# Thirty-two row buffers, spread padding, 79 deliveries a phase and a re-ordered last batch in an attention + mixture-of-experts layer

## Chip, cores and metric

One NeuronCore of a Trainium2 chip. The metric is the device time of one execution in microseconds (us), given as the median of several runs.

## The reference

```python
x = layernorm(x + attention(x))        # x: [8, 1024, 128] fp32, one head of width 128
# mixture of experts on the 8192 rows of x
probs = softmax(x @ Wr + br)           # 16 experts
w, idx = top_k(probs, 2);  w = w / sum(w)
h = gelu(layernorm(x @ W1[e] + b1[e]) * g1[e] + be1[e])    # for each expert e
y = h @ W2[e] + b2[e]
x = layernorm(x + w[0] * y[idx[0]] + w[1] * y[idx[1]])
```

## The kernel before

**Part one, attention and routing.** `batch(n)` of each engine runs over 8 sequences, each of 8 query tiles; step s (0 to 63) is one tile of 128 queries. The steps are software-pipelined by hand: TensorE (PE) computes scores for s+1, transposes the probabilities of s (`turn`) and multiplies them with the values of an earlier group (`weigh`). Four tiles form a chunk C (0 to 15). A chunk is finished some steps later: ScalarE (ACT) copies the weighted values (`copy_values`), PE projects them (`attend`), VectorE (DVE) adds the residual and takes mean and variance (`attention_rows`), GpSimd (POOL) computes 1/sqrt(variance) and the router's logits (`scale`, L391 to L407), ACT writes the normalised rows (`normalise`), DVE picks two experts (`pick_experts`), PE counts ranks (`rank_picks`), DVE turns ranks into row addresses (`place_rows`), POOL writes the integer addresses (`addresses`) and sends the rows out (`scatter`, L446). One indirect DMA scatters 128 rows of 528 bytes; slot s of `routed` holds the rows by their first (s = 0) or second expert (s = 1), sorted by expert, and a row also carries its address in the other slot, its token number and its two gates. B = 14 and A = 15 are the last two chunks. POOL also adds bias and input (`residual`, L414 and L418) and splits values (`low_inputs`, L424). Semaphores join the engines; each engine works off its own list in program order, so the order written there sets the order of the work.

**Between the parts.** From the last counts DVE builds a table (L1232 to L1276) of up to 80 tiles of 128 rows per slot, each tile of one expert. The end of each expert's region is padded with a block of `pad_row` (`pads`, L328 and L330), issued from SyncE (SP), eight of slot 0 from ACT.

**Part two, the experts.** `PHASE` = 20 groups of `CHUNK` = 4 tiles per slot, `GROUPS` = 40 in all. SP's queue fetches a group's rows (`rows(g)`, L346: one register load and 4 DMAs of 66 KB) into one of `ROW_BUFFERS` = 12 buffers, and waits there for the delivery of group g - 12, since a row buffer also holds the addresses of its delivery. PE transposes rows (`turn_rows`), multiplies with W1, DVE takes the variance and 1/sqrt, ACT normalises and applies gelu, PE multiplies with W2; DVE scales by the gate and adds (`take_result`, L1339). PE's list has `turn_rows(m+4)` and `first_product(m+3)` ahead of `second_product(m)`. In the first phase (groups 0 to 19) POOL delivers the result with an indirect DMA per tile (`deliver`, L486) to `partial`, at the rows' places in slot 1. In the second phase SP also fetches these partial rows (`partial_rows(g)`, L353, 4 buffers), DVE adds them, DVE and ACT make the last layer norm, and POOL delivers to `out`. Three output buffers (`OUT_BUFFERS`) tie group g to the delivery of g - 3. SP's order before the change:

```python
await_scattered(0)                       # all rows of slot 0 and its pads have landed
for g in range(ROW_BUFFERS): rows(g)     # groups 0 to 11
pads(1, range(0, E, 4))                  # 32 DMAs
for g in range(ROW_BUFFERS, PHASE): rows(g)
await_scattered(1)
for g in range(PHASE, PHASE + LEAD): rows(g)            # LEAD = 7
# all partial pads landed, deliveries 17 to 19 landed
for g in range(PHASE, GROUPS):
    partial_rows(g)
    if within(g + LEAD): rows(g + LEAD)
```

Of the kernel before, what the change touches and what calls it, by code (L numbers as in the profile page):

```python
# [11 lines left out]
ALU = mybir.AluOpType  # L12
# [3 lines left out]
P = 128  # L16
# [26 lines left out]
def post_ln_moe_layer(nc, x, w_q, b_q, w_k, b_k, w_v, b_v, w_out, b_out,  # L43
# [21 lines left out]
    ROW_BUFFERS, OUT_BUFFERS, PARTIAL_BUFFERS = 12, 3, 4  # L65
    PLACE, TOKEN, GATE = D, D + 1, D + 2
    assert CHUNK * PHASE <= P and 2 * E <= P and PHASE > ROW_BUFFERS

    with ExitStack() as ctx, ExitStack() as late:
# [190 lines left out]

        def within(g):
            return 0 <= g < GROUPS
# [11 lines left out]
        def await_delivery(engine, g):  # L274
            engine.wait_ge(delivered[g % OUT_BUFFERS], 16 * CHUNK * (g // OUT_BUFFERS + 1))
# [14 lines left out]
        def _(sp):  # L290
# [69 lines left out]
            LEAD = 7  # L360
            await_scattered(0)
            for g in range(ROW_BUFFERS):
                rows(g)
            pads(1, range(0, E, 4))
            for g in range(ROW_BUFFERS, PHASE):
                rows(g)
            await_scattered(1)
            for g in range(PHASE, PHASE + LEAD):
                rows(g)
# [3 lines left out]
            for g in range(PHASE, GROUPS):  # L373
                partial_rows(g)
                if within(g + LEAD):
                    rows(g + LEAD)
# [5 lines left out]
        def _(pool):  # L382
# [8 lines left out]
            def scale(C):  # L391
# [5 lines left out]
                pool.tensor_tensor(shift[:, c, :], minus_mean[:, c, :], rstd[:, c, :], ALU.mult).then_inc(rstd_ready, 1)  # L397

# [54 lines left out]
            for C in range(B):  # L453
                if C % 2 == 0:
                    low_inputs(C // 2 + 1)
                scale(C)
                if C:
# [4 lines left out]
                residual(C + 2)  # L462
            scatter(B - 2, 1, range(0, 1))
            scale(B)
            addresses(B - 1)
            scatter(B - 1, 0)
            scale(A)
            addresses(B)
            scatter(B, 0)
            addresses(A)  # L470
            scatter(A, 0)
            scatter(B - 2, 1, range(1, CHUNK))
# [3 lines left out]
            def deliver(g):  # L476
# [7 lines left out]
                for t in range(CHUNK):  # L484
# [10 lines left out]
        def _(pe):  # L495
# [161 lines left out]
            def batch(n):  # L657
                projecting = n + 1 < NB
                for j in range(TILES):
# [6 lines left out]
                    if projecting:  # L666
                        project_step(n + 1, j, C)
                    turn(s)
# [27 lines left out]
            attend(B, 0)  # L696
            attend(B, 1)
            weigh(A, 0)
            weigh(A, 1)
            rank_picks(B - 1)  # L700
# [99 lines left out]
        def _(act):  # L800
# [66 lines left out]
            def batch(n):  # L867
                projecting = n + 1 < NB
                for j in range(TILES):
                    s = TILES * n + j  # L870
                    if projecting and j in PROJECTION_AT:
                        project(n + 1, PROJECTION_AT[j])
                    take_turned(s)
# [4 lines left out]
                    route_step(s // CHUNK, j % CHUNK)  # L878
# [103 lines left out]
        def _(dve):  # L982
# [106 lines left out]

            def pick_experts(C):  # L1090
                dve.wait_ge(logits_ready, 2 * C + 2)
# [78 lines left out]
            def batch(n):  # L1170
                projecting = n + 1 < NB
                for j in range(TILES):
# [3 lines left out]
                    if projecting and j in PROJECTION_AT:  # L1176
                        project(n + 1, PROJECTION_AT[j])
                    low_turned(s)
# [40 lines left out]
            attention_rows(B, 0)  # L1219
            attention_rows(B, 1)  # L1220
            place_rows(B - 1)
# [279 lines left out]
```

## Time and profile before

| what | value |
|---|---|
| runs of the kernel before | 590.73, 589.00, 589.81 us; median 589.81 |
| the profiled execution, own time | 588.84 us |
| its span (first to last instruction) | 587.0 us |
| TensorE clock granted, mean | 0.932 of 2.4 GHz |
| part one (first step to the last scatter of slot 0) | 0 to about 333 us |
| first phase of part two, first to last delivery issued | 354.3 to 460.6 us |
| second phase, first to last delivery issued | 475.4 to 581.5 us |

Times in the rows are microseconds from the start of the span. `L446` is a line of the kernel, an engine's name with a q (SPq, POOLq) is its queue of instructions, `x4` says that a row merges four instructions, and in brackets stands how long the engine was idle before and what ended that. "issue" means that the profile shows nothing that the engine waited for.

### The profile page before, as it was taken

To read this page: it belongs to the slowest core of one execution; us is meant where nothing else is said; L and a number is where in the kernel's file an instruction comes from. 1 tells how busy PE (TensorE), PEld (TensorE's weight loads), DVE (VectorE), ACT (ScalarE), POOL (GpSimd) and SP (SyncE) were. 2 spreads that over 40 slices of the span, in tenths; PEclk is the share of its full clock that TensorE was granted. 3 is DMA by queue.
4 is the path that set the end of the run, shared out by engine and by line. 5 is a ranking of instruction groups with operands and counts; after the bars stand their busy time and mean duration, and the time that the engine had idled before them with its cause. 6 is when DMAs were issued, how large, how long until landed. Compare 5 with 4: busy or idle time off the path is not lost.

```text
span 587.0 us, 12439 instructions
## 1 busy us (share of the span) xinstructions
PE 499.6 (85%) x3019; PEld 388.7 (66%) x3019; DVE 432.7 (74%) x2069; ACT 357.8 (61%) x868; POOL 354.9 (60%) x450
## 2 busy tenths in 40 slices
PE   8999999999999999999984579959998368888740
PEld 5877777777777778777763257747876256666530
DVE  5879788778887788888876357747877188888970
ACT  3757987567665766657652046646776257877740
POOL 1011157576566665766777776775777347767775
PEclk9999999999999999999997699989999769898855
DMA  5900000011001100010000565555431145555310
GB/s 171 276 12 1 1 18 30 29 37 33 20 24 39 38 25 23 29 39 32 29 29 29 138 150 141 152 149 139 110 95 52 41 127 148 139 147 144 107 45 0
DMA packets 54677, 43.85 MB, mean 75 GB/s; under 512 B 10825, under 2 KB 48409, under 8 KB 54608
## 3 DMA queue, kind: packets, MB, share of 16 engines
q1 hardware_dynamic: 44240, 25.44, 16.8%
q0 software_dynamic: 9216, 17.07, 8.9%
q10 hardware_dynamic: 1152, 0.54, 0.4%
q8 instruction: 28, 0.46, 0.3%
q14 instruction: 41, 0.34, 0.2%
HBM read 22.73 MB, written 22.35 MB: 77 GB/s over the span
## 4 chain that ended last, share of the span: by engine, by line
PE 52%; DVE 12%; SPq 11%; issue 10%; POOL 8%; DMA 3%; ACT 3%; POOLq 0%; ACTq 0%; DVEq 0%
PE value_sum L599 9%; PE turned L579 9%; POOL partial_rows L486 5%; SPq L346 5%; PE scores L499 5%; PE scores L501 4%; PE scores L500 4%; SPq L353 4%; PE work L608 2%; PE value_sum L501 2%; PE value_sum L499 2%; PE value_sum L500 2%; SPq L338 2%; DVE raw_max L1053 2%; DVE row_out L1339 2%
## 5 line engine op out<-in xcount | busy, mean ns | idle before, releaser
L446 POOL DMA_INDIRECT routed_rows<-x,place x128 | 125.7, 982 | 46.8 <-issue 33.7
L486 POOL DMA_INDIRECT out_dram<-row_out,row_in x80 | 78.7, 984 | 42.2 <-issue 25.1
L486 POOL DMA_INDIRECT partial_rows<-row_out,row_in x80 | 78.8, 984 | 31.0 <-issue 22.5
L1053 DVE TENSOR_REDUCE raw_max<-scores 128x1 f32<-128x1024 f32 x64 | 78.2, 1221 | 15.5 <-PE scores L501 14.9
L943 ACT ACTIVATE actT<-turned,g_cols 128x128 f32<-128x128 f32 x160 | 60.4, 457 | 41.6 <-PE turned L755 41.6
L825 ACT ACTIVATE probs<-scores,minus_max 128x1024 f32<-128x1024 f32 x64 | 72.1, 1127 | 9.6 <-DVE minus_max L1055 9.6
L579 PE MATMUL turned<-ident,probs 128*128 128x128 f32 x512 | 67.1, 274 | 2.7 <-ACT probs L825 2.5
L836 ACT COPY pT<-turned 128x512 f32<-128x512 f32 x64 | 37.4, 585 | 45.0 <-PE turned L579 45.0
L579 PEld LDWEIGHTS turned<-ident,probs 128*128 128x128 f32 x512 | 58.2, 141 | 10.0 <-ACT probs L825 5.1
L599 PE MATMUL value_sum<-pT,x_tok 128*128 128x512 f32 x128 | 60.2, 594 | 0.0
L499 PE MATMUL scores<-xT_hi,qT_hi 128*128 128x512 f32 x128 | 55.3, 432 | 0.2 <-DVE xT_lo L1005 0.2
L1043 DVE TENSOR_TENSOR pT_lo<-turned,pT 128x512 fp32r<-128x512 f32 x64 | 44.1, 690 | 14.3 <-ACT pT L836 13.8
L1331 DVE BATCH_NORM_STATS2 row_stats<-scores 128x6 f32<-128x128 f32 x160 | 43.8, 289 | 14.5 <-PE scores L740 13.5
L933 ACT ACTIVATE normed<-scores,row_rstd 128x128 f32<-128x128 f32 x160 | 45.5, 370 | 10.1 <-DVE row_rstd L1320 8.3
L501 PE MATMUL scores<-xT_hi,qT_lo 128*128 128x512 f32 x128 | 50.5, 395 | 0.0
L500 PE MATMUL scores<-xT_lo,qT_hi 128*128 128x512 f32 x128 | 50.2, 392 | 0.0
L740 PE MATMUL scores<-weights,inT 128*128 x320 | 49.3, 300 | 0.0
L755 PE MATMUL turned<-ident,normed 128*128 128x128 f32 x160 | 27.0, 294 | 20.5 <-ACT normed L933 20.5
L740 PEld LDWEIGHTS scores<-weights,inT 128*128 128x128 f32 x320 | 41.4, 202 | 3.4 <-issue 0.8
L953 ACT ACTIVATE row_out<-total_row,row_rstd 128x128 f32<-128x128 f32 x80 | 25.6, 398 | 23.7 <-DVE row_rstd L1320 23.5
L394 POOL TENSOR_TENSOR rstd<-var,minus_half 128x4 f32<-128x4 f32 x16 | 16.7, 1042 | 38.2 <-DVE minus_mean L1087 38.0
L836 ACT CAST pT<-turned 128x512 fp32r<-128x512 f32 x64 | 38.2, 597 | 0.0
(225 smaller groups left out, 1145.1 us busy)
## 6 DMA issues: line engine op xcount, KB each, us to landing
row_in<-routed_rows SPq DMA_DIRECT2D x160, 66.0 KB
partial_in<-partial_rows SPq DMA_DIRECT2D x80, 64.0 KB
x_tok<-in_L_attn_x_dram SPq DMA_DIRECT2D x8, 512.0 KB, 4.6
routed_rows<-x,place POOLq DMA_INDIRECT x128, 2.4
routed_rows<-pad_row SPq DMA_DIRECT2D x24, 66.0 KB
partial_rows<-row_out,row_in POOLq DMA_INDIRECT x80
out_dram<-row_out,row_in POOLq DMA_INDIRECT x80
partial_rows<-pad_row SPq DMA_DIRECT2D x16, 64.0 KB
```

The source lines that it names most:

```text
L446: pool.indirect_dma_start(routed[s], bass.IndirectOffsetOnAxis(ap=place[rows_buffer(C)][:, t, s:s + 1], axis=0), x1[rows_buffer(C)][:, t, ...
L486: pool.indirect_dma_start(target, bass.IndirectOffsetOnAxis(ap=index, axis=0), row_out[g % OUT_BUFFERS][:, t, :], None, bounds_check=size ...
L499: pe.matmul(dst, a_hi, b_hi, start=start, stop=False)
L500: pe.matmul(dst, a_hi, b_lo, start=False, stop=False)
L501: return pe.matmul(dst, a_lo, b_hi, start=False, stop=stop)
L579: mm = pe.transpose(turned[:, h, t * P:(t + 1) * P], probs[s % 2][:, k * P:(k + 1) * P], ident[:])
L599: mm = pe.matmul(value_sum[:], x_tok[n][:, k, :], pT[c][h][:, i, :], **ends)
L740: mm = pe.matmul(dst[:, t * H:(t + 1) * H], operand[:, t * P:(t + 1) * P], weights[:, i, bass.ds(experts[t], 1), :], start=False, stop=(t ...
L825: act.activation(probs[s % 2][:], scores[s % 2][:].rearrange("p a b -> p (a b)"), ACT.Exp, bias=minus_max[:, s % 2:s % 2 + 1], accum_out=t ...
L836: act.copy(pT[c][h][:, :, r * P:(r + 1) * P], turned[:, h, :].rearrange("p (k q) -> p k q", k=KH))\
L943: a = act.activation(actT[g % 2][:, cols], turned[:, g % 2, cols], ACT.Gelu, bias=g_cols[:, 1, bass.ds(experts[t], 1)], scale=g_cols[:, 0, ...
L1053: then(dve.tensor_reduce(raw_max[:, b:b + 1], scores[b][:], AX.XY, ALU.max, negate=True))
```

## The change

Part two:

- `ROW_BUFFERS` 12 becomes 32. Groups 20 to 31 then wait for no delivery, and 32 to 39 for that of group g - 32.
- SP issues the rows of groups 0 to 8, then after each of 8, 9, 10 and 11 the pads of four experts (8 DMAs), then rows 12 to 19, waits for slot 1, and issues **all** rows 20 to 39 ahead of the first `partial_rows`. The twenty `partial_rows` follow with nothing between them.
- The last group of each phase delivers 3 tiles rather than 4. A slot has at most 64 + 15 = 79 tiles that hold rows, so tile 80 is always padding.

Part one, last batch only:

- PE: in step 63 `weigh(14, 3)` comes ahead of `turn(63)`; `rank_picks(13)` comes between `attend(14, 0)` and `attend(14, 1)` rather than inside `weigh(15)`.
- ACT: step 62 leaves `normalise(13)` out; step 63 is `copy_values(14)`, `take_turned(63)`, `normalise(13)`.
- DVE: step 63 is `pick_experts(13)`, then `low_turned(63)`; `place_rows(13)` comes ahead of `attention_rows(14, 1)`. For chunks 14 and 15 DVE computes the logits itself (`weigh_logits`, two operations), and POOL's `scale` returns ahead of them.
- POOL: `residual(15)` moves ahead of the addresses of chunk 12; the order after that is written out anew.

```diff
-    ROW_BUFFERS, OUT_BUFFERS, PARTIAL_BUFFERS = 12, 3, 4
+    ROW_BUFFERS, OUT_BUFFERS, PARTIAL_BUFFERS = 32, 3, 4
...
+        def delivered_tiles(g):
+            return CHUNK - 1 if g % PHASE == PHASE - 1 else CHUNK
...
-            engine.wait_ge(delivered[g % OUT_BUFFERS], 16 * CHUNK * (g // OUT_BUFFERS + 1))
+            engine.wait_ge(delivered[g % OUT_BUFFERS],
+                           16 * sum(delivered_tiles(i) for i in range(g % OUT_BUFFERS, g + 1, OUT_BUFFERS)))
...
-            LEAD = 7
+            FIRST = 8
             await_scattered(0)
-            for g in range(ROW_BUFFERS):
+            for g in range(FIRST):
                 rows(g)
-            pads(1, range(0, E, 4))
-            for g in range(ROW_BUFFERS, PHASE):
+            for g in range(FIRST, PHASE):
                 rows(g)
+                if 4 * (g - FIRST) < E:
+                    pads(1, [4 * (g - FIRST)])
             await_scattered(1)
-            for g in range(PHASE, PHASE + LEAD):
+            for g in range(PHASE, GROUPS):
                 rows(g)
...
             for g in range(PHASE, GROUPS):
                 partial_rows(g)
-                if within(g + LEAD):
-                    rows(g + LEAD)
...
                 pool.tensor_tensor(shift[:, c, :], minus_mean[:, c, :], rstd[:, c, :], ALU.mult).then_inc(rstd_ready, 1)
+                if C >= B:
+                    return
...
                 scale(C)
+                if C == B - 1:
+                    residual(A)
                 if C:
                     addresses(C - 1)
                     scatter(C - 1, 0)
                 if 1 <= C < B - 1:
                     scatter(C - 1, 1)
-                residual(C + 2)
+                if C < B - 1:
+                    residual(C + 2)
+
+            addresses(B - 1)
+            scale(B)
+            scatter(B - 1, 0, range(0, 3))
+            scale(A)
+            scatter(B - 1, 0, range(3, CHUNK))
+            addresses(B)
             scatter(B - 2, 1, range(0, 1))
-            scale(B)
-            addresses(B - 1)
-            scatter(B - 1, 0)
-            scale(A)
-            addresses(B)
             scatter(B, 0)
             addresses(A)
+            scatter(B - 2, 1, range(1, 2))
             scatter(A, 0)
-            scatter(B - 2, 1, range(1, CHUNK))
+            scatter(B - 2, 1, range(2, CHUNK))
...
-                for t in range(CHUNK):
+                for t in range(delivered_tiles(g)):
...
+                    if s + 1 == NB * TILES:
+                        weigh(C - 1, r)
+                        turn(s)
+                        continue
...
             attend(B, 0)
+            rank_picks(B - 1)
             attend(B, 1)
             weigh(A, 0)
             weigh(A, 1)
-            rank_picks(B - 1)
...
+                    if s + 1 == NB * TILES:
+                        copy_values(B)
+                        take_turned(s)
+                        normalise(B - 1)
+                        continue
...
+                    if s + 2 < NB * TILES:
+                        route_step(s // CHUNK, j % CHUNK)
...
+            def weigh_logits(C):
+                c = C % 2
+                dve.wait_ge(rstd_ready, 2 * C + 1)
+                dve.wait_ge(mask_ready, C)
+                dve.tensor_tensor(logits[:, :, 0:E], summed[:, :, D:DE], ..., ALU.mult).then_inc(logits_ready, 1)
+                dve.wait_ge(logits_ready, 2 * C + 1)
+                dve.tensor_tensor(logits[:, :, 0:E], logits[:, :, 0:E], ..., ALU.add).then_inc(logits_ready, 1)
+
             def pick_experts(C):
+                if C >= B:
+                    weigh_logits(C)
...
+                    if s + 1 == NB * TILES:
+                        pick_experts(B - 1)
+                        low_turned(s)
+                        continue
...
             attention_rows(B, 0)
+            place_rows(B - 1)
             attention_rows(B, 1)
-            place_rows(B - 1)
```

## Rows read from the trace of the kernel before

**Rows 1.** The page: busy time and share of each engine.
```profile
PE 499.6 (85%) x3019; PEld 388.7 (66%) x3019; DVE 432.7 (74%) x2069; ACT 357.8 (61%) x868; POOL 354.9 (60%) x450
```

**Rows 2.** Timeline of POOL, deliveries of both phases (start, us, what, idle before).
```profile
354.30 1.00 POOL L486 DMA_INDIRECT partial_rows<-row_out,row_in  x1 [2.46 <-DVE row_out L1339]
...
400.03 0.98 POOL L486 DMA_INDIRECT partial_rows<-row_out,row_in  x1 [4.55 <-DVE row_out L1339]
...
460.62 0.98 POOL L486 DMA_INDIRECT partial_rows<-row_out,row_in  x1 [0.30 <-issue]
475.40 0.98 POOL L486 DMA_INDIRECT out_dram<-row_out,row_in  x1 [13.80 <-ACT row_out L953]
...
522.21 0.98 POOL L486 DMA_INDIRECT out_dram<-row_out,row_in  x1 [2.18 <-issue]
...
581.50 0.98 POOL L486 DMA_INDIRECT out_dram<-row_out,row_in  x1 [0.30 <-issue]
```

**Rows 3.** Timeline of SP's queue, part two.
```profile
334.72 32.74 SPq L346 DMA_DIRECT2D row_in<-routed_rows  x48
...
388.24 20.48 SPq L346 DMA_DIRECT2D row_in<-routed_rows  x32
...
463.38 1.88 SPq L353 DMA_DIRECT2D partial_in<-partial_rows  x4
465.89 1.88 SPq L346 DMA_DIRECT2D row_in<-routed_rows  x4
468.40 1.88 SPq L353 DMA_DIRECT2D partial_in<-partial_rows  x4
...
533.40 18.61 SPq L353 DMA_DIRECT2D partial_in<-partial_rows  x28
```

**Rows 4.** Timeline of PE, the transposes of group 12.
```profile
391.89 1.12 PE L731 MATMUL scores<-ident,row_in 128*128 128x128 f32 x4 [5.83 <-DMA row_in<-routed_rows]
```

**Rows 5.** The chain of waits at the end of the first phase.
```profile
460.62 2.11 DMA partial_rows<-row_out,row_in
```

**Rows 6.** Timelines of DVE and ACT, start of the second phase.
```profile
466.85 1.12 DVE L1339 SCALAR_TENSOR_TENSOR total_row<-value_sum,row_in,partial_in 128x128 f32<-128x128 f32 x4 [13.53 <-DMA partial_in<-partial_rows]
...
471.87 0.35 DVE L1339 SCALAR_TENSOR_TENSOR total_row<-work,row_in,partial_in 128x128 f32<-128x128 f32 x1 [0.61 <-DMA partial_in<-partial_rows]
...
473.33 1.28 ACT L953 ACTIVATE row_out<-total_row,row_rstd 128x128 f32<-128x128 f32 x4 [14.44 <-DVE row_rstd L1320]
```

**Rows 7.** Waits between 463 and 540 us (total us, times, longest).
```profile
DVE total_row L1339 <- DMA partial_in<-partial_rows: 22.8, 13, 13.5
```

**Rows 8.** Timeline of POOL in the last batch.
```profile
301.79 0.19 POOL L438 CAST place<-place_f 128x8 uint32<-128x8 f32 x1 [1.12 <-DVE place_f L1131]
...
307.92 1.28 POOL L414 TENSOR_TENSOR x_res<-x_tok,bvo_bc 128x512 f32<-128x512 f32 x1
309.14 0.33 POOL L418 TENSOR_TENSOR x_res<-xw,bvo_bc 128x64 f32<-128x64 f32 x1
...
311.92 0.29 POOL L400 TENSOR_TENSOR logits<-summed,rstd 128x64 f32<-128x64 f32 x1
312.30 0.32 POOL L404 TENSOR_TENSOR logits<-logits,br_bc 128x64 f32<-128x64 f32 x1
...
313.78 1.08 POOL L446 DMA_INDIRECT routed_rows<-x,place  x1 [0.79 <-POOL x L439]
```

**Rows 9.** Timelines of PE and DVE in the last batch.
```profile
305.58 3.60 PE L599 MATMUL value_sum<-pT,x_tok 128*128 128x512 f32 x8
...
314.60 1.19 DVE L1072 SCALAR_TENSOR_TENSOR summed<-scores,inv_total,x_res 128x144 f32<-128x144 f32 x4 [0.41 <-DVE inv_total L1064]
```

**Rows 10.** Timeline of DVE, two operations that run beside POOL's L414 and L418.
```profile
308.46 0.77 DVE L1085 TENSOR_SCALAR var<-mean_var 128x4 f32<-128x4 f32 x1
309.35 0.15 DVE L1112 TENSOR_TENSOR gate_sum<-expd 128x4 f32<-128x4 f32 x1
```

**Rows 11.** Engines by stretch: busy us of PE, PEld, DVE, ACT, POOL, granted clock, DMA share, GB/s.
```profile
391.00:397.00 6.00, 5.11 (x24) 4.16 (x25) 0.00 (x0) 1.63 (x5) 3.56 (x4) 0.50 0.56 149
```

More of the change, by code:

```diff
@@ L64, in post_ln_moe_layer @@
     GROUPS = 2 * PHASE
-    ROW_BUFFERS, OUT_BUFFERS, PARTIAL_BUFFERS = 12, 3, 4
+    ROW_BUFFERS, OUT_BUFFERS, PARTIAL_BUFFERS = 32, 3, 4
     PLACE, TOKEN, GATE = D, D + 1, D + 2
-    assert CHUNK * PHASE <= P and 2 * E <= P and PHASE > ROW_BUFFERS
+    assert CHUNK * PHASE <= P and 2 * E <= P and GROUPS > ROW_BUFFERS > PHASE
     with ExitStack() as ctx, ExitStack() as late:
@@ L877, in batch @@
                         high_inputs(n + 1)
-                    route_step(s // CHUNK, j % CHUNK)
+                    if s + 2 < NB * TILES:
+                        route_step(s // CHUNK, j % CHUNK)
                     if n == 1:
@@ L1088, in attention_rows @@
                     .then_inc(var_ready, 1)
+            def weigh_logits(C):
+                c = C % 2
+                dve.wait_ge(rstd_ready, 2 * C + 1)
+                dve.wait_ge(mask_ready, C)
+                dve.tensor_tensor(logits[:, :, 0:E], summed[:, :, D:DE],
+                                  rstd[:, c, :].rearrange("p (t a) -> p t a", a=1).to_broadcast([P, CHUNK, E]),
+                                  ALU.mult).then_inc(logits_ready, 1)
+                dve.wait_ge(logits_ready, 2 * C + 1)
+                dve.tensor_tensor(logits[:, :, 0:E], logits[:, :, 0:E],
+                                  br_bc[:].rearrange("p (a e) -> p a e", a=1).to_broadcast([P, CHUNK, E]),
+                                  ALU.add).then_inc(logits_ready, 1)
             def pick_experts(C):
+                if C >= B:
+                    weigh_logits(C)
                 dve.wait_ge(logits_ready, 2 * C + 2)
```

## The prediction

> **What bounds the kernel now.** I read the shares first [rows 1]. PE is the busiest, but a share is a mean over two unlike parts, so I went on to the timelines, and only to the parts that the change touches: the last batch (from about 300 us) and part two.
>
> Part two is POOL's. Its deliveries stand in a file with a fixed pitch: from 400.03 to 460.62 us there are 48 of them, (460.62 - 400.03) / 47 = 1.289 us each, with 0.98 us of work and 0.30 of issue [rows 2]. A group of four costs 5.16 us whatever the other engines do. From 522.21 to 581.50 the pitch is the same: 59.29 / 46 = 1.289. Three things interrupt this file, and they are what the change can win:
>
> - A stop of 4.55 us at 400.03, ahead of group 8 [rows 2]. PE had waited 5.83 us for the rows of group 12 [rows 4], which SP began to issue only at 388.24, behind 32 pads [rows 3]; `second_product(8)` stands behind `turn_rows(12)` in PE's list. After that idle time the granted clock is 0.50 for the next 6 us, the 1.2 GHz level [rows 11].
> - The joint between the phases, 460.62 to 475.40. The last delivery takes 2.11 us to land [rows 5], SP issues the first partial rows at 463.38 [rows 3], DVE adds them at 466.85, those of the next group at 471.87, and the first output is scaled at 473.33 [rows 6].
> - Gaps early in the second phase. From 475.40 to 522.21 are 33 pitches, 42.5 us, but 46.8 have passed: 4.3 us lost. 2.18 - 0.30 = 1.9 of them are one stop that the profile puts down to nothing [rows 2]; the other 2.4 are waits. DVE waits for partial rows 13 times there [rows 7], since SP issues a partial group (2.51 us) and a row group (2.51 us) in turn [rows 3], 5.02 at best, and with its own small stops 70.0 / 13 = 5.39 us (463.38 to 533.40, 13 pairs). SP is slower than POOL's 5.16 until 533.
>
> **The last batch.** What sets the end here is the last scatter of slot 0, since SP's first row fetch (334.72 [rows 3]) waits for it. POOL's list from 300.5 us:
> - Removed: the two logit operations of chunks 14 and 15, 311.92 to 312.62 with the gap between them [rows 8], 0.7 each: -1.4.
> - `residual(15)` fills the 1.12 us that POOL waited for the addresses of chunk 12 [rows 8]: -1.1.
> - Each `scatter` right behind `addresses` begins 0.79 us later, one behind other work 0.30 [rows 2, 8]. Three such places now have a scale or a scatter of chunk 12 between them: -1.5.
> - One more scatter of chunk 12 stands ahead of the last of slot 0 (two, where there was one): +1.3.
> - A new wait: POOL reaches `scale(15)` after three scatters of chunk 13, at about 313.8, and DVE's variance of chunk 15 comes at 315.4. I get that by following PE: `weigh(14, 3)` no longer waits behind `turn(63)`, so `weigh(15)` starts near 304.1 rather than 305.58 and `attention_rows(15)` near 312.65 rather than 314.60 [rows 9]. Behind the waiting POOL stand eleven scatters that SP waits for: +1.6.
>
> Sum -1.1; followed step by step with all waits it is -1.4. I take **-1.3**. DVE's two operations for the logits cost it about 0.5 us a chunk in place of a wait for POOL: nothing, as long as `scale(15)` is later than they are. The table of tiles is ready some 3 us earlier and wins nothing, as SP waits for the scatters. Slot 1's scatters, 14 behind the last of slot 0 rather than 15, end before the first delivery and cost nothing.
>
> What speaks against this part is the pair of engines that share a port. DVE's variance of chunk 14 took 0.77 us in place of 0.17 at other chunks and ended when POOL's `residual` did (308.46 + 0.77 = 309.23; 307.92 + 1.28 = 309.20) [rows 8, 10]; moving the residual removes that. But it now runs at 300.5 beside `place_rows(12)`. The only two-input operation that the rows show beside such work, at 309.35 with L418 at 309.14 to 309.47, took its usual 0.15 us [rows 8, 10], so I let it pass free. If it blocks, DVE loses up to 1.2 us there, `weigh(15)` and the variance of 15 come 1.2 later, and the part is worth -0.1. The Trainium skill, "SBUF — State Buffer", section "SBUF: two separate sides", says that the port pair is an exclusive lock, and counts a VectorE operation with two SBUF inputs against a GpSimd operation that reads SBUF among those that fully block. By it the end of this part would be the -0.1; the row of 0.77 agrees with the lock, that of 0.15 does not. Bounds of the part: -0.1 and -2.5 (no wait at `scale(15)`).
>
> **The stop at group 8.** Rows of group 12 are issued behind the same 12 groups and 32 pads as before, only in another order. So 388.24 becomes 386.9, and the stop stays as long, 4.55 us. Groups 9 to 11 are now later; by the pitches group 11 lands near 381, about when PE wants it, and costs at most 1 us of PE, hidden behind the stop. If the wait for the table leaves PE cold at the start, that too (up to 3 us) ends in the stop. Bounds: 0 and -2 (a shorter wait that leaves the clock up). I take 0.
>
> **The joint.** By POOL: group 8 at 398.7, then 47 deliveries, the last begun at 398.7 + 46 x 1.289 = 458.0, landed at 460.1, SP's registers loaded at 460.7: -2.7 against 463.38. By SP: it now has 28 groups of rows (12 to 39) between 386.9 and the first partial rows, where it had 15. Unhindered groups took 21.2 / 8 = 2.65 us with loads (388.24 on) and 33.4 / 12 = 2.79 (334.72 on) [rows 3]; the floor is 2.51. With 2.70: 386.9 + 75.6 = 462.5. SP is the later, so **-0.9**. Bounds: -2.7, and +2 at 2.8 with the tail's worst case.
>
> The second group's partial rows are issued 2.5 us earlier (nothing between them), so the wait of 0.61 at 471.87 goes [rows 6]: **-0.6**. DVE's own work from 466.85 on stays.
>
> **The second phase.** SP has only partial rows, 2.6 us a group (18.61 us for 28 DMAs) [rows 3], so POOL runs at its pitch. Of the 2.4 us of waits I keep 0.4 for the cold first group: **-2.0**. The unexplained stop of 1.9 stays, having no cause that the change touches. Bounds 0 (ACT, whose work per group leaves POOL little slack, takes SP's place) and -4.3.
>
> **79 deliveries.** In the first phase it is already in the joint, hidden behind SP. In the second it ends the file: **-1.3**.
>
> **Sum.** -0.9 - 0.6 - 2.0 - 1.3 = -4.8 us. The profiled execution took 588.84 us (span 587.0), so 584.0; it lies 0.97 below the median of the runs, 589.81, and against that I expect **585.0**. 0.3% of that, 1.8 us, is about what a measurement of this kernel can tell from no change.
>
> **Rivals.**
> 1. *POOL keeps the joint and the stop shrinks.* SP issues at 2.55 a group, PE waits less for group 12, the unexplained stop is chance: -2.7 - 1 - 0.6 - 3 - 1.3 = -8.6, 581.2. For it: eight groups at 2.65 in a row. Against: SP stops somewhere in each long stretch.
> 2. *The fetches were never in the way.* If ACT, not SP, spaces the second phase and the tail is eaten by the port, and its cold start takes the 0.6 too, what is left is the 1.3 of the 79th delivery and 0 to 0.5 at the joint: 588.0 to 588.5, within 0.3%. For it: with SP done at 533 the pitch is POOL's, but so it is from 522 on, while SP still alternates.
> 3. *Slower: the partial rows queue behind all row fetches.* Place: SP's queue at the joint. Each 0.1 us a group costs 2.8 us there. The other terms are worth 3.9, so the change is lost when the first partial rows come after 463.38 + 3.9 = 467.3, that is above 2.87 us a group, and it is slower by 1.8 above 2.94. At 3.05 the time is about 592. For it: groups 0 to 11 took 2.79, with the scatters beside them, and now deliveries run beside all 28. Against: so they did beside the eight at 2.65.
> 4. *The last delivery of a phase carries rows, or the buffers are waited for after all.* The count of tiles excludes the first; groups 32 to 39 wait for deliveries 0 to 7, done by 395. Nothing to price.
>
> **Chances.** Forecast 0.60 (582.5 to 587.5), rival 1 0.16, rival 2 0.15, rival 3 0.09, of which some 0.03 lies within 0.3%. So faster by over 0.3% (below 588.0) 0.78, within it 0.15, slower 0.07. The range takes in the forecast, most of rivals 1 and 2: 581.0 to 588.5.
>
> **What the next profile would show.** Right: `row_in` fetches in one unbroken run from about 387 to 462, then 20 partial groups at 2.6 us; DVE hardly waits for `partial_in` after the first; POOL's deliveries at 1.289 from about 473 on; PE still waits near 386 to 390 for `row_in`. Wrong: a first partial fetch after 466; the stop at group 8 gone, or moved to groups 9 to 11; a DVE operation of over 0.5 us in `place_rows(12)`; gaps in POOL's second file ended by ACT's `row_out`.

## The result, and the profile after

| | before | changed |
|---|---|---|
| Median, first comparison | 589.96 us (589.0 to 590.73) | 584.93 us (584.07 to 585.75) |
| Ratio of the medians | | 0.9915, interval 0.9891 to 0.9939 |
| Repeat on a second chip | 588.42 | 584.73, ratio 0.9945, interval 0.9913 to 0.9976 |
| Repeat on a third chip | 588.68 | 585.66, ratio 0.9948, interval 0.993 to 0.9966 |
| Profiled execution, its span | 588.84, 587.0 | 584.19, 582.4 |

The kernel is faster, by 5.0 us in the first comparison and by 3.7 and 3.0 in the repeats, against 4.8 forecast. One run of the kernel before on the second chip was in a slower state (959.63 us); it stands in the median of 588.42 and not in the ratio, and without it the 3.7 is 3.5. The total hides one step that missed and one that came out near nothing, so it is taken apart below.

The page of the changed kernel, busy time and share by engine, beside [rows 1]:
```profile
PE 505.5 (87%) x3019; PEld 394.1 (68%) x3019; DVE 435.8 (75%) x2073; ACT 356.2 (61%) x868; POOL 351.2 (60%) x444
```
The timeline of POOL, both phases, beside [rows 2]:
```profile
358.37 0.99 POOL L499 DMA_INDIRECT partial_rows<-row_out,row_in  x1 [6.52 <-DVE row_out L1381]
...
399.99 0.98 POOL L499 DMA_INDIRECT partial_rows<-row_out,row_in  x1 [0.44 <-issue]
...
459.20 0.98 POOL L499 DMA_INDIRECT partial_rows<-row_out,row_in  x1 [0.31 <-issue]
474.54 0.98 POOL L499 DMA_INDIRECT out_dram<-row_out,row_in  x1 [14.36 <-ACT row_out L977]
...
576.93 0.98 POOL L499 DMA_INDIRECT out_dram<-row_out,row_in  x1 [0.30 <-issue]
```
The timeline of SP's queue, part two, beside [rows 3]:
```profile
336.03 23.30 SPq L351 DMA_DIRECT2D row_in<-routed_rows  x36
...
388.03 74.39 SPq L351 DMA_DIRECT2D row_in<-routed_rows  x112
463.18 82.30 SPq L358 DMA_DIRECT2D partial_in<-partial_rows  x80
```
POOL has 6 instructions fewer: four logit operations and two deliveries. Read the other two views from the end. Here the last output comes 581.50 - 576.93 = 4.57 us earlier. From the first output to the last it took 106.10 us before and takes 102.39: one delivery of 1.29 less, and 2.42 of gaps less. The first output comes 0.86 earlier, and only 0.20 of that is at the joint (SP's first partial rows at 463.18 instead of 463.38). So the gain lies behind the joint. Ahead of it two things happened that were not forecast: SP's first row fetch is 1.31 us later, not earlier (336.03 against 334.72), and the first delivery is 4.07 later while group 8 leaves at the same time, with its stop gone.

A part of the 1.31 is chance. DVE's first reduction of step 63 starts at 298.51 in the trace of before and at 299.53 in this one, an offset that is there at the first step already, ahead of all that the change touches. Over all traces that start lies between 298.1 and 299.7. So the last batch is compared **from that start**: 334.72 - 298.51 = 36.21 us before, 336.03 - 299.53 = 36.50 now. The last batch became 0.3 us longer; -1.3 was forecast. The other two traces of the changed kernel, shown below, have 36.51.

The timeline of DVE in the last batch of the changed kernel, and those of POOL beside [rows 8], of the same stretch and of `scale(15)`:
```profile
301.65 1.22 DVE L1150 TENSOR_TENSOR gate_sum<-expd 128x4 f32<-128x4 f32 x1
```
```profile
301.56 1.29 POOL L421 TENSOR_TENSOR x_res<-x_tok,bvo_bc 128x512 f32<-128x512 f32 x1
302.81 0.31 POOL L425 TENSOR_TENSOR x_res<-xw,bvo_bc 128x64 f32<-128x64 f32 x1
303.88 0.19 POOL L445 CAST place<-place_f 128x8 uint32<-128x8 f32 x1 [0.67 <-DVE place_f L1169]
...
317.70 1.09 POOL L399 TENSOR_TENSOR rstd<-var,minus_half 128x4 f32<-128x4 f32 x1 [2.02 <-DVE minus_mean L1111]
```
This is the sign that the prediction gave for the port: an operation of 0.15 us [rows 10] in `place_rows(12)` takes 1.22, and ends (302.87) when POOL's 1.29 us of `residual(15)` do (302.85). The two repeats have 1.22 and 1.23 there. Further on POOL waits 2.02 us at `scale(15)`.

The timelines of PE at groups 0 and 12 (the second beside [rows 4]), and the engines by stretch, with the columns of [rows 11]. Of the stretches, the first is of the kernel before, the others are of the changed one:
```profile
340.03 1.09 PE L749 MATMUL scores<-ident,row_in 128*128 128x128 f32 x4 [4.60 <-DMA row_in<-routed_rows]
...
391.86 0.66 PE L749 MATMUL scores<-ident,row_in 128*128 128x128 f32 x4 [1.62 <-DMA row_in<-routed_rows]
```
```profile
338.00:345.00 7.00, 5.80 (x41) 4.28 (x41) 2.87 (x18) 1.17 (x2) 5.34 (x6) 1.00 0.59 141
```
```profile
338.00:345.00 7.00, 4.97 (x21) 3.88 (x22) 0.27 (x2) 0.58 (x1) 5.32 (x6) 0.51 0.65 158
345.00:352.00 7.00, 7.00 (x29) 4.68 (x28) 5.79 (x37) 2.56 (x7) 5.33 (x6) 0.52 0.75 163
...
391.00:397.00 6.00, 5.04 (x26) 4.18 (x27) 2.36 (x20) 2.57 (x8) 4.76 (x5) 0.64 0.58 140
```
The table of tiles is ready early, so PE's warming products run out and it idles for 4.60 us before its first rows. The granted clock then is 0.51 and 0.52, the 1.2 GHz level, for 14 us; in the kernel before it was 1.00 in 338 to 345. From the first row fetch to the first delivery it takes 22.34 us instead of 19.58. POOL's file thus starts late, and from 358.37 on 32 deliveries at 1.289 end at 399.62: group 8 leaves at 399.99 because of the late start, no longer because of the wait for group 12, which is 1.62 us. In this trace one delay has replaced the other.

The timeline of DVE and the waits between 463 and 540 us, beside [rows 6, 7]:
```profile
466.65 1.13 DVE L1381 SCALAR_TENSOR_TENSOR total_row<-value_sum,row_in,partial_in 128x128 f32<-128x128 f32 x4 [10.88 <-DMA partial_in<-partial_rows]
...
471.01 0.35 DVE L1381 SCALAR_TENSOR_TENSOR total_row<-work,row_in,partial_in 128x128 f32<-128x128 f32 x1
```
```profile
DVE total_row L1381 <- DMA partial_in<-partial_rows: 10.9, 1, 10.9
```
DVE waited for partial rows 13 times there; now once, at the joint. The partial fetches themselves take 82.30 / 20 = 4.1 us a group and not the forecast 2.6, since SP waits 13 times, 27.7 us in all, for DVE to free one of the four partial buffers; at POOL's 5.16 a group that costs nothing.

### The profile page after: what moved, and what is told of

The parts are those of the page before. It is cut to its first block, busy times and chain, and to the rows that moved or that the text cites. A ratio compares the mean times of both kernels' runs of the same rounds, so it can differ in the third digit from the quotient of the medians.

```text
span 582.4 us, 12438 instructions
## 1 busy us (share of the span) xinstructions
PE 505.5 (87%) x3019; PEld 394.1 (68%) x3019; DVE 435.8 (75%) x2073; ACT 356.2 (61%) x868; POOL 351.2 (60%) x444
## 4 chain that ended last, share of the span: by engine, by line
PE 55%; DVE 9%; issue 9%; ACT 9%; SPq 8%; POOL 5%; DMA 2%; ACTq 1%; POOLq 0%; DVEq 0%
PE value_sum L612 10%; PE turned L592 9%; PE scores L512 5%; PE scores L514 4%; PE scores L513 4%; SPq L351 4%; ACT row_out L977 3%; ACT normed L957 3%; PE turned L773 3%; POOL partial_rows L499 2%; PE work L621 2%; PE value_sum L514 2%; PE value_sum L512 2%; PE value_sum L513 2%; PE scores L758 2%
## 5 line engine op out<-in xcount | busy, mean ns | idle before, releaser
L499 POOL DMA_INDIRECT partial_rows<-row_out,row_in x79 | 77.6, 982 | 30.7 <-issue 22.7
L758 PE MATMUL scores<-weights,inT 128*128 x320 | 50.9, 307 | 0.0
L758 PEld LDWEIGHTS scores<-weights,inT 128*128 128x128 f32 x320 | 42.8, 208 | 3.5 <-issue 0.6
L773 PE MATMUL turned<-ident,normed 128*128 128x128 f32 x160 | 27.7, 300 | 18.0 <-ACT normed L957 17.0
```

The source lines that it names most:

```text
L499: pool.indirect_dma_start(target, bass.IndirectOffsetOnAxis(ap=index, axis=0), row_out[g % OUT_BUFFERS][:, t, :], None, bounds_check=size ...
L758: mm = pe.matmul(dst[:, t * H:(t + 1) * H], operand[:, t * P:(t + 1) * P], weights[:, i, bass.ds(experts[t], 1), :], start=False, stop=(t ...
```

## The experiments

After the first comparison my theory was: part two brings all of it, by the second phase and the 79th delivery; the last batch brings nothing, since `residual(15)` locks DVE out. The rival was that the last batch helps as forecast and the clock of PE eats it. The kernels are told in three groups, each of one chip. Times of a group stand beside its own runs of the kernel before: 588.25 us, 588.42 and 588.68.

### The two halves, the lock, the 79th delivery

**Part two's changes on the old last batch.**
```diff
 (the kernel before)
-    ROW_BUFFERS, OUT_BUFFERS, PARTIAL_BUFFERS = 12, 3, 4
+    ROW_BUFFERS, OUT_BUFFERS, PARTIAL_BUFFERS = 32, 3, 4
...
+            return CHUNK - 1 if g % PHASE == PHASE - 1 else CHUNK
...
-            LEAD = 7
+            FIRST = 8
```


> The kernel before with the changes of part two alone (32 row buffers, spread pads, rows ahead of partial rows, 79 deliveries); the last batch as before. Theory: the last batch's new order brought nothing, since POOL's residual(15) held up an operation of DVE by 1.1 us, so this one is as fast as the changed kernel, within 0.5 us: 5 to 5.5 us below the kernel before. PE is at 2.4 GHz when the first rows arrive (granted clock 1.0 from 338 to 345), and the stop of POOL at group 8 is back with 3 to 4.5 us, at no cost to the end. Rival: the new order brings the 1.3 us that was forecast, and this one is 1.3 slower than the changed kernel, some 3.7 us below the kernel before.

Measured: 585.86 us, ratio 0.9955 (0.9937 to 0.9974). Its first row fetch comes 36.20 us behind the start of step 63, as in the kernel before, and the changed kernel has 36.50 to 36.51 in its three traces. The gain is that of the whole change in the repeats, so the new last batch brings nothing that can be measured. Three parts of the expectation missed. The gain is 2.6 us by the ratio and not 5 to 5.5. The granted clock of 338 to 345 us is 0.76 and not 1.0. And the stop at group 8 did not come back (group 8 leaves at 397.98 with only the usual 0.30 ahead of it): with the pads spread, PE waits 1.60 us at 384.40 for the rows of group 11, and POOL stops for 1.31 us ahead of group 7.

The timelines of POOL and of SP's queue in this kernel, at the joint:
```profile
457.28 0.98 POOL L491 DMA_INDIRECT partial_rows<-row_out,row_in  x1 [0.30 <-issue]
475.08 0.98 POOL L491 DMA_INDIRECT out_dram<-row_out,row_in  x1 [16.82 <-ACT row_out L958]
```
```profile
463.80 5.91 SPq L358 DMA_DIRECT2D partial_in<-partial_rows  x10
```
POOL's last delivery starts 1.92 us earlier than in the changed kernel and wins nothing: SP is still busy with row fetches until just before 463.80. At the joint SP is the later, by 6.5 - 2.76 = 3.8 us (2.76 is the delay from POOL's last delivery to the partial fetch in [rows 2, 3], 460.62 to 463.38).

**The new last batch alone.**
```diff
-    ROW_BUFFERS, OUT_BUFFERS, PARTIAL_BUFFERS = 32, 3, 4
+    ROW_BUFFERS, OUT_BUFFERS, PARTIAL_BUFFERS = 12, 3, 4
...
-            return CHUNK - 1 if g % PHASE == PHASE - 1 else CHUNK
+            return CHUNK
...
-            FIRST = 8
+            LEAD = 7
```


> The changed kernel with part two as before; only the last batch's new order is left. Theory: the first row fetch comes within 0.5 us of where it came before, and the time is within 0.5 us of the kernel before; PE is cold (granted clock near 0.5) when the first rows arrive, the first delivery is 3 us late, and the stop at group 8 is shorter by as much. Rival 1: 1.3 us faster than before. Rival 2: the cold start is paid in full, and it is 3 us slower.

Measured: 588.85 us, 1.0013 (0.9993 to 1.0033): no difference, as expected. The first delivery is 2.97 us later, also as expected. Gaps of the second phase 4.95 us (4.27 in [rows 2]), first output to last 106.78. It has SP's old list, and still no stop at group 8. So the old list alone does not make the stop of [rows 2]; that POOL must also start early enough to meet it is my reading of the two traces.

**`residual(15)` behind one scatter of chunk 14.**
```diff
-                if C == B - 1:
-                    residual(A)
...
-            scatter(B - 1, 0, range(0, 3))
+            scatter(B - 1, 0, range(0, 1))
+            residual(A)
+            scatter(B - 1, 0, range(1, 3))
```


> The changed kernel with residual(15) moved between the first and the second scatter of chunk 13, where POOL idled later on. Theory (shared port): DVE's first two-input operation in place_rows(12) is back from 1.22 to 0.15 us, everything of the last batch comes about 1 us earlier, and so does the end, since SP's queue sets the time from the first row fetch to the joint: 1.0 us below the changed kernel. Rival 1 (the 1.22 us was no lock but chance): it stays near 1.2 and the time is unchanged. Rival 2: the operation is short again, but scale(15) waits as long and the first row fetch stays where it was.

Measured: 585.11 us, 0.9948 (0.9927 to 0.9968), first row fetch 36.46 us behind step 63, as unmoved: the expected 1.0 us did not come. DVE's timeline and POOL's say why:
```profile
301.77 0.15 DVE L1150 TENSOR_TENSOR gate_sum<-expd 128x4 f32<-128x4 f32 x1
...
312.80 1.68 DVE L1136 TENSOR_TENSOR shifted<-logits 128x72 f32<-128x72 f32 x1
```
```profile
313.11 1.28 POOL L421 TENSOR_TENSOR x_res<-x_tok,bvo_bc 128x512 f32<-128x512 f32 x1
314.32 0.32 POOL L425 TENSOR_TENSOR x_res<-xw,bvo_bc 128x64 f32<-128x64 f32 x1
```
The operation that had taken 1.22 us is back at 0.15, which shows that the residual held it. But the same pair of POOL operations now holds another DVE operation with two inputs from SBUF, in `pick_experts(14)`: 1.68 us, where the changed kernel has 0.21. The lock was moved, not removed. In this trace POOL stops for 1.67 us ahead of group 8 although its first delivery is as late as 358.50 us, so a late start does not always swallow the stop; the kernel with fewer rows ahead, below, stops there for 2.65 us behind a start at 355.39.

**80 deliveries in both phases.**
```diff
-            return CHUNK - 1 if g % PHASE == PHASE - 1 else CHUNK
+            return CHUNK
```


> The changed kernel with 80 deliveries in each phase again. Theory: the first phase ends in SP's queue, so its 80th delivery is hidden; only that of the second phase counts: 1.3 us above the changed kernel, and the first partial fetch is not later by more than 0.5 us. Rival (POOL sets both phases): 2.6 us above it, with the first partial fetch 1.3 later.

Measured: 586.91 us, 0.998 (0.996 to 0.9999), 0.0035 above the changed kernel's ratio in its first repeat: 2.1 us, and the two intervals together leave some 2.2 us, which can't tell one delivery from two. The trace can. POOL's last delivery of phase one starts at 459.09 and SP's partial rows at 463.94, 4.85 later, where 2.76 would do, so the 80th of that phase is hidden behind SP. The other stands at the end of the file and costs its 1.29.

### Without the lock, and with POOL as the bound of the joint

The repeat of the changed kernel:

> The changed kernel once more, unaltered, so that the experiments have it on their own chip. It was 0.9915 of the kernel before on another chip. Theory: the gain is spaced as its first trace has it, so 4.5 to 5.5 us below the kernel before here too. Rival: with the last batch undone the gain was 2.6 us on the first chip of the experiments, so the gain is about 3 us there, and the first comparison with four runs a side was lucky.

584.73 us, 0.9945, which is nearer to the rival's 3 us than to the 4.5 to 5.5 that I expected. In this trace the phase-two gaps are 0.71 us, and the first partial fetch is 165.93 us behind step 63 (164.87 before).

**`residual(15)` earlier, between scatters of chunk 12.**
```diff
-                if C == B - 1:
-                    residual(A)
...
-                    scatter(C - 1, 0)
+                    if C == B - 1:
+                        scatter(C - 1, 0, range(0, 1))
+                        residual(A)
+                        scatter(C - 1, 0, range(1, CHUNK))
+                    else:
+                        scatter(C - 1, 0)
```


> The changed kernel with residual(15) between the first and the second scatter of chunk 12, where DVE has no two-input operation from SBUF to do. The first attempt put it beside pick_experts(14), and there DVE's L1136 took 1.68 us in place of 0.21. Theory: no operation of DVE from 301 to 320 us takes over 0.7 us but attention_rows' and the statistics'; attention_rows(15) comes 0.9 us earlier, so do scale(15) and the first row fetch (35.6 us after the reduction of step 63, in place of 36.5), and the end: 0.9 us below the changed kernel. Rival: POOL itself, 0.75 us later at scale(14) than with the residual in its idle time, gives the gain back: first row fetch at 36.3 or later.

Measured: 583.12 us, 0.9915 (0.9882 to 0.9947). No DVE operation is held here, and the three timelines (DVE, POOL, SP's queue) read:
```profile
301.30 0.15 DVE L1153 TENSOR_TENSOR gate_sum<-expd 128x4 f32<-128x4 f32 x1
```
```profile
304.69 1.28 POOL L421 TENSOR_TENSOR x_res<-x_tok,bvo_bc 128x512 f32<-128x512 f32 x1
305.92 0.32 POOL L425 TENSOR_TENSOR x_res<-xw,bvo_bc 128x64 f32<-128x64 f32 x1
...
316.35 1.09 POOL L399 TENSOR_TENSOR rstd<-var,minus_half 128x4 f32<-128x4 f32 x1 [0.62 <-DVE minus_mean L1114]
```
```profile
334.69 23.27 SPq L351 DMA_DIRECT2D row_in<-routed_rows  x36
```
POOL's wait at `scale(15)` is 0.62 us in place of 2.02, and its scatters behind `addresses(15)` begin 27.39 us behind step 63, against 327.93 - 299.53 = 28.40. The first row fetch follows them: 334.69 - 299.19 = 35.50 us, 1.0 earlier than in the changed kernel. The two kernels below that have this edit begin those scatters at 27.41 and 27.42, so the 1.0 us on POOL repeats; their fetches come at 35.94 and 36.31. They have 8 pads more ahead of the wait, which may be why; no run separates it. So a residual outside every lock is worth 1.0 of the 1.6 us by which that step missed, as far as POOL's scatters tell. By the medians this kernel is 1.6 us below the changed one, with overlapping intervals, so the time alone does not prove it.

**Fewer rows ahead of the partial rows:** 20 to 33, the last six one by one behind the partial rows of 24 to 29.
```diff
-            for g in range(PHASE, GROUPS):
+            for g in range(PHASE, 34):
                 rows(g)
...
                 partial_rows(g)
+                if 24 <= g and within(g + 10):
+                    rows(g + 10)
```


> The changed kernel with rows 20 to 33 fetched ahead of the first partial rows, and 34 to 39 one group behind each of the partial groups 24 to 29. Theory (SP's queue sets the joint): SP is done with rows some 16 us earlier and waits for the last delivery; the first partial fetch comes 2.7 us after POOL's last delivery of the phase begins, 1 to 3 us sooner than in the changed kernel, and the time falls by as much; the second phase keeps its pitch. Rival (POOL sets the joint, SP only looks busy): the joint stays within 0.5 us, and the alternation costs gaps in the second phase again, so it is slower by 0 to 1 us.

Measured: 583.11 us, 0.9902 (0.9868 to 0.9936). The first partial rows come at 461.38, 2.76 us behind POOL's last delivery at 458.62: the joint is POOL's again, 163.22 us behind step 63, against 164.77 in the mean of the changed kernel's three traces. The second phase loses 2.45 us, no more than the changed kernel in one of its traces.

**Both, with 8 pads (one call of `pads`) moved ahead of the wait and more products to warm PE.**
```diff
 (both edits above, and)
+            pads(1, [0])
             await_scattered(0)
...
-                if 4 * (g - FIRST) < E:
-                    pads(1, [4 * (g - FIRST)])
+                if 4 * (g - FIRST + 1) < E:
+                    pads(1, [4 * (g - FIRST + 1)])
...
-            unread_products(24)
+            unread_products(38)
```


> All that the readings point to, on top of the changed kernel: residual(15) as in the run before, fewer rows ahead of the partial rows, the first eight pads of slot 1 issued in SP's idle time ahead of the first rows, and 38 unread products of PE in place of 24, so that its clock is at 2.4 GHz when rows arrive. Theory: first delivery 19.6 us after the first row fetch (22.3 cold), no stop at group 8, POOL's file unbroken to the joint, which comes 122.8 us after the first row fetch in place of 127: some 5 us below the changed kernel, and about 580. Rival (the cold start and the stop do not matter): no better than the sum of the two single edits, 2 to 3 us.

Measured: 581.73 us, 0.989 (0.9857 to 0.9922). The joint is POOL's (456.84 to 459.60), but PE was not kept warm. PE's timeline and the stretch of 338 to 345 us:
```profile
338.30 0.63 PE L755 MATMUL scores<-ident,row_in 128*128 128x128 f32 x4 [1.96 <-DMA row_in<-routed_rows]
```
```profile
338.00:345.00 7.00, 6.09 (x28) 4.54 (x30) 2.25 (x13) 1.17 (x2) 5.17 (x7) 0.60 0.65 160
```
An idle time of 1.96 us was still followed by a clock of 0.60 in the mean of the stretch, and the first delivery came 21.84 us behind the first fetch. The expected 580 was missed by 1.7 us. What was left to try was a warm PE.

### The clock, and the old alternation

The second repeat of the changed kernel:

> The changed kernel unaltered, as the measure for the three others on the same chip. Expected 3 to 5 us below the kernel before, as in the two comparisons so far (0.9915 and 0.9945).

585.66 us, 0.9948; gaps of the second phase 2.44 us, first partial fetch 164.72 behind step 63. The two repeats differ in one stop. Here is this trace, POOL ahead of group 22 and the stretch before it, and then the same stretch of the first repeat:
```profile
488.02 0.98 POOL L499 DMA_INDIRECT out_dram<-row_out,row_in  x1 [1.95 <-ACT row_out L977]
```
```profile
480.00:484.00 4.00, 4.00 (x21) 3.58 (x21) 2.57 (x19) 1.47 (x6) 2.73 (x4) 0.50 0.41 118
```
```profile
480.00:484.00 4.00, 4.00 (x35) 3.40 (x34) 3.72 (x26) 3.12 (x11) 2.93 (x3) 0.99 0.46 141
```
Behind the joint PE comes back from the 1.2 GHz level earlier in the one than in the other. Where it is still at 0.50, ACT waits 2.60 us for PE's transposes in place of 0.88, and POOL stops for 1.95 us ahead of group 22; at 0.99 there is no stop.

**SP alternates again, with 32 buffers.**
```diff
-            for g in range(PHASE, GROUPS):
+            LEAD = 7
+            for g in range(PHASE, PHASE + LEAD):
                 rows(g)
...
                 partial_rows(g)
+                if within(g + LEAD):
+                    rows(g + LEAD)
```


> The changed kernel with the old order of SP's queue in the second phase alone: rows 20 to 26 ahead, then a partial group and a row group in turn. 32 buffers, spread pads, 79 deliveries and the last batch stay. Theory: the joint comes when POOL's last delivery has landed, 1 to 2.5 us sooner than in the changed kernel; but the second partial group is issued 5.0 us behind the first, and POOL loses 4 to 5 us in gaps in the second phase in place of 0.7 to 1.9; in sum 1 to 3 us above the changed kernel. Rival (the old gaps were chance or ACT's): gaps stay below 2.5 us and the kernel is 1 to 2 us faster than the changed one.

Measured: 585.66 us, 0.995 (0.9932 to 0.9967), the same as the changed kernel on its chip. I had expected it slower: a miss. The waits between 463 and 540 us:
```profile
DVE total_row L1384 <- DMA partial_in<-partial_rows: 19.3, 10, 12.5
```
DVE's ten waits are back and the second phase loses 3.32 us: about 1.6 more than the changed kernel's mean of (1.85 + 0.71 + 2.44) / 3 = 1.67, but only 0.9 more than its trace on the same chip, which has the same stop ahead of group 22. Its first output comes 0.5 later behind the first partial fetch. But that fetch is POOL's here (460.00 to 462.75 us), 163.61 behind step 63, about 1.2 earlier. By the traces all rows ahead buys between 0.2 and 1 us net, below what the times can tell, and the waits for partial rows cost POOL less than I had taken them for.

**PE kept warm to its first rows, nothing else.**
```diff
-            unread_products(24)
+            unread_products(46)
```


> The changed kernel with 46 unread products of PE in place of 24, so that PE is busy until the first rows arrive. Theory: PE keeps 2.4 GHz through 338 to 352 us, the first delivery comes 19.6 us after the first row fetch in place of 22, POOL ends the first phase up to 2 us earlier, and nothing of it reaches the end, since the first partial fetch waits for SP's own list (127 to 129 us after the first row fetch): 0 +- 0.5 us against the changed kernel. Rival (POOL's file sets the joint): 2 us faster.

Measured: 585.15 us, 0.9945 (0.9928 to 0.9962), as the changed kernel. The stretch of 338 to 345 us, and the timelines of POOL and of SP's queue:
```profile
338.00:345.00 7.00, 5.71 (x38) 3.74 (x37) 2.14 (x12) 1.17 (x2) 5.17 (x7) 1.00 0.65 160
```
```profile
355.30 0.99 POOL L499 DMA_INDIRECT partial_rows<-row_out,row_in  x1 [4.31 <-DVE row_out L1381]
...
456.52 0.98 POOL L499 DMA_INDIRECT partial_rows<-row_out,row_in  x1 [0.31 <-issue]
474.93 0.98 POOL L499 DMA_INDIRECT out_dram<-row_out,row_in  x1 [17.43 <-ACT row_out L977]
```
```profile
454.89 7.88 SPq L351 DMA_DIRECT2D row_in<-routed_rows  x13
463.52 6.74 SPq L358 DMA_DIRECT2D partial_in<-partial_rows  x11
```
The clock is 1.00, the 2.4 GHz level. The first delivery is 3.07 us earlier than in the changed kernel, 2.29 of it behind the first row fetch (20.05 us in place of 22.34), and the last of the phase 2.68. All of it ends at the joint, where SP's partial rows come 7.00 us behind POOL's last delivery, and 2.76 would do. The cold PE is real, and costs nothing while SP sets the joint.

**All of it: the kernel with both edits and the pad, and 46 products.**
```diff
 (the kernel with both edits and the pad ahead)
-            unread_products(38)
+            unread_products(46)
```


> The fastest version so far (residual(15) beside no two-input operation, fewer rows ahead, eight pads ahead of the first rows) with 46 unread products in place of 38; with 38, PE idled 1.96 us ahead of the first rows and its clock fell to 0.60 in the stretch behind. Theory: here SP no longer sets the joint, so the same warm start that wins nothing in the changed kernel is paid out: first delivery 19.6 us after the first row fetch in place of 21.8, joint and end 2 us earlier, 7 us below the changed kernel less what the chips differ: ratio to the kernel before about 0.985. Rival (another wait holds group 8 or the joint): as the version with 38 within 0.5 us, 0.989.

Measured: 580.40 us (579.33 to 581.46), 0.987 (0.9849 to 0.9891): the fastest, 8.3 us below the kernel before and 5.3 below the changed one on the same chip. POOL, then SP's queue, then 338 to 352 us:
```profile
353.24 0.99 POOL L505 DMA_INDIRECT partial_rows<-row_out,row_in  x1 [3.82 <-DVE row_out L1387]
...
454.97 0.98 POOL L505 DMA_INDIRECT partial_rows<-row_out,row_in  x1 [0.30 <-issue]
469.10 0.98 POOL L505 DMA_INDIRECT out_dram<-row_out,row_in  x1 [13.15 <-ACT row_out L983]
...
572.08 0.98 POOL L505 DMA_INDIRECT out_dram<-row_out,row_in  x1 [0.30 <-issue]
```
```profile
457.73 12.25 SPq L358 DMA_DIRECT2D partial_in<-partial_rows  x19
```
```profile
338.00:345.00 7.00, 5.95 (x41) 4.35 (x42) 3.05 (x19) 1.38 (x3) 5.21 (x6) 1.00 0.68 165
345.00:352.00 7.00, 5.80 (x46) 4.58 (x46) 6.00 (x37) 4.93 (x15) 3.50 (x4) 1.00 0.61 140
```
Of the 7 us expected below the changed kernel, 5.3 came. The ratio does not set this kernel apart from the one with 38 products; the traces do. The first delivery comes 18.85 us behind the first row fetch in place of 21.84. The joint follows POOL (454.97 + 2.76 = 457.73) and comes 159.65 us behind step 63 in place of 161.17, and the last output is 1.55 us earlier by the same measure.

## Why the prediction was right or wrong

**The last batch failed.** The step gave -1.3 us, with -0.1 as the bound if the port blocks; measured from step 63 it is +0.3, beyond that bound. What failed is "I let it pass free". I chose the row of 0.15 us at 309.35 over the row of 0.77. But the 0.15 had run beside the short L418 alone, and it ended (309.50) when L418 did (309.47), so it could not show a free port; `residual(15)` puts L421's 1.29 us beside `place_rows(12)`. What the trace shows is 1.22 us for L1150, and two experiments settle it: with the residual moved away it is 0.15. The rule of the Trainium skill that the prediction weighed ("SBUF — State Buffer", section "SBUF: two separate sides", an exclusive lock against a VectorE operation with two SBUF inputs) agrees with 1.22 and 1.68. The recorded starts do not tell which side will wait: the operation of 1.68 us begins at 312.80, ahead of POOL's at 313.11. Outside every lock the step gains 1.0 us. The other 0.6 is in my step-by-step account of POOL's list: POOL reaches `scale(15)` 16.2 us behind the start of step 63, where the forecast's 313.8 is 15.3. No experiment separates its parts.

**The stop at group 8** was forecast to stay as it is, a term of 0. The time of group 8 did stay (400.03 and 399.99), the stop did not. A cold PE, which I had named and let end in the stop, starts POOL's file so late that nothing is left to wait. Nor would the stop have stayed as long without that: in the kernels with part two alone and with a warm PE, group 8 leaves at 397.98 and 397.31, with 0 and 0.4 us lost just ahead of it. The term is right by luck, its mechanism half.

**The joint**, -0.9: SP was the later as forecast, at 2.68, 2.72 and 2.72 us a group against my 2.70. But the fetch of group 12 was to come 1.3 earlier and did not, so the first partial fetch is 163.65, 165.93 and 164.72 us behind step 63, against 164.87: -0.1 in the mean. The last batch missed by 1.6 us and the joint by 0.8 only, since the way between them was shorter than forecast: 127.15, 129.42 and 128.21 us from the first row fetch to the first partial fetch, where the forecast has 462.5 - 333.4 = 129.1.

**The second group's partial rows**, -0.6: the first output follows the first partial fetch by 11.36, 11.33 and 11.46 us instead of 12.02, so -0.6 to -0.7. Right.

**The gaps of the second phase**, -2.0: from 4.27 (4.95 with the new last batch alone) to 1.85, 0.71 and 2.44, so -2.6 in the mean. The size is near, the split is not. From group 23 on POOL loses nothing more, 1.4 us less than before; I had put all of that down to SP's alternation, but with the alternation back (ten waits) POOL loses 0.4 us there. The stop of 1.9 that I kept is 0.5 in all three traces, without a cause that I know, which brings 1.4 more. And the first two groups behind the joint lose 1.4, 0.4 and 2.0 us in the three traces in place of the 0.4 that I kept for them (1.0 before), with the stop ended by ACT that I had named as a sign of being wrong; it goes with the cold PE behind the joint. So two errors cancel inside this term.

**The 79th delivery**, -1.3: right, -1.29, in the second phase alone.

So the forecast of 585.0 met 584.93 by errors that cancel: the last batch and the joint were too good by 0.8 at the joint, the gaps were too bad by 0.6. That is luck. Rival 3, the row fetches in front of the partial rows, was real in kind: they hold the joint by up to 7.00 - 2.76 = 4.2 us in the runs above, at less than the 2.87 us a group where it would have turned the sign. (Its last price is a slip: 3.05 us a group puts the first partial rows at 472.3 and the time at about 595 us, not 592.) Rival 1's joint came about only when rows were taken from in front of the partial rows. How large the gain is stays open between 3 and 5 us. The terms measured from step 63 give -0.1 - 0.7 - 2.6 - 1.3 = -4.7 from the one trace of the old list with the old last batch, and the repeats give 3.0 and 3.7 by the medians; I had one trace of the kernel before, and can't say how usual its gaps of 4.27 are.

## What to carry to other kernels

When transfers are moved ahead in a queue, multiply the issues that now stand before the next wait by their measured pitch: here 28 groups at 2.7 us took the joint from POOL, and moving six groups back returned it. A second-line gain (a warmer PE, a shorter list on POOL) shows in the time only once the later of two queues at a joint is shortened, so try such edits together as well as alone. And before an operation is moved into an engine's idle time, list what the engine that shares its port does there.

## What the runs showed of the hardware

- A two-input operation of DVE that takes 0.15 or 0.21 us takes 1.22 or 1.68 when it meets POOL's pair of operations on the residual (1.28 or 1.29 and 0.31 or 0.32 us), and ends within 0.1 us of the longer of the two (302.87 beside 302.85, 314.48 beside 314.39).
- The idle time just before a group of rows does not tell PE's clock by itself. Ahead of group 0, by the granted clock in the mean of 338 to 345 us, 1.76 us was followed by 1.00 in the kernel before, 1.54 us by 0.76 in the one with part two alone, 1.96 by 0.60 in the one with 38 products, and 0.51 and 0.74 us, with 46 products, by 1.00.
- Fetching a row group costs SP 2.51 us at best and 2.68 to 2.73 in the mean of 28, with stops of its own. The same 12 groups and 32 pads took it between 51.7 and 53.5 us.
- POOL stops ahead of its 114th delivery of part two, for 0.8 to 2.2 us where 0.3 is usual, in all fourteen traces: it is the 34th of the second phase behind 80 of the first, and the 35th behind 79. The stop thus goes by the count and not by the group. It is the unexplained stop of [rows 2]; its cause and its size (2.18 before, about 0.8 in the changed kernel) stay open.
